# Six local layers of a hybrid transformer run as one sequence of 128-token tile steps instead of a loop of an attention phase and a feed-forward phase

## What was changed

All six layers, 96 tiles, become one sequence of tile steps, unrolled, without a barrier between. The feed-forward part of a group of four tiles is cut into four pieces which ride in the steps 7, 8, 9 and 10 after the group's first tile: normalising, gate products and GELU, up products and gating, down products and residual. Centring is one product with I - 1/128 instead of a mean product and a subtraction. The attention weighing and its division are done in two halves, so that scores and weighed values share two PSUM banks in place of four, and the layer's output product goes to the first half of the turning banks. Gate values are stored with their bias and one GELU goes over all three parts. Weights have two buffers and ScalarE's queue fetches the next layer's during a layer; the unscaled tables are fetched once a stage, and GpSimd scales each tile's [4, 64] part ahead. The opening copy of the tokens and the closing addition go.

```diff
+GROUPS = LAYERS * NG
+TILES = LAYERS * NT
+NORM_LAG, GATE_LAG, UP_LAG, DOWN_LAG = 7, 8, 9, 10
+def lagging(k, lag):
+    g, late = divmod(k - lag, 4)
+    return g if late == 0 and 0 <= g < GROUPS else None
+def local_pipeline(nc, c, lw, io, xa, xb, x):
...
+proj = ps("ll_proj", [P, 2, GW])
+ring = ps("ll_ring", [P, 2, GW])
+so = ps("ll_so", [P, 2, GW])
+ff = ps("ll_ff", [P, 2, GW])
+s_ps = so[:].rearrange("p r (a n) -> p r a n", a=PAIRS)
+o_ps = so[:, :, 0:4 * VROW].rearrange("p r (j n) -> p r j n", j=4)
+y_ps = ring[:, 0, 0:P]
...
+    steps = 4 * (GROUPS - 1) + DOWN_LAG + 1
     def pipeline(step):
-        for k in range(NT + 2):
-            step(k, k % 2, k < NT, 1 <= k <= NT, k >= 2)
+        for k in range(steps):
+            step(k, k % 2, k < TILES, 1 <= k <= TILES, 2 <= k < TILES + 2)
...
+        def take_group(g):
...
+            sp.wait_ge(y_added, 4 * g + 4)
+            if g:
+                sp.wait_ge(centered, g)
+            for rows, late in ((slice(0, HALF), 0), (slice(HALF, P), 1)):
+                at = PAD + g % NG * GW - late
+                sp.dma_start(fx[rows, :], xb[rows, at:at + GW]).then_inc(fx_ready, 16)
...
+        def turn_weights(i):
...
             pe.wait_ge(weights_ready, kc + 1)
-            for i in range(2):
-                if kc:
-                    pe.wait_ge(o_stored, 2 * (kc - 1) + i + 1)
-                turn(i, lambda p: pw[:, p].rearrange("p r n -> p (r n)"), w_turned)
-        def turn_keys():
+            if kc and i == 1:
+                pe.wait_ge(o_stored, 2 * kc)
+            if kc and i == 0:
+                pe.wait_ge(y_added, kc)
+            turn(i, lambda j: pw[:, 4 * i + j].rearrange("p r n -> p (r n)"), w_turned)
...
+        def weigh(half):
...
+            if half:
+                pe.wait_ge(out_ready, 2 * kc + 1)
+            else:
+                wait_windows(pe, kc)
+            pe.wait_ge(w_stored, 2 * kc + half + 1)
+            for p in range(4 * half, 4 * half + 4):
...
+        def center(g):
...
+            pe.wait_ge(fx_ready, 32 * (g + 1))
+            if g:
+                pe.wait_ge(h_ready, 3 * g)
+            pe.matmul(ff[:, 0, :], c.center_w[:], fx[:], start=True, stop=True).then_inc(centered, 1)
+        def variance(g):
...
+            pe.wait_ge(f_squared, g + 1)
+            if g:
+                pe.wait_ge(f_added, g)
+            pe.matmul(ff[:, 1, :], c.mean_w[:], fq[:], start=True, stop=True).then_inc(var_ready, 1)
+        def gate(g, j):
...
+            m = FF_ROWS[j]
+            if j == 0:
+                pe.wait_ge(f_scaled, g + 1)
+                pe.wait_ge(f_logged, g + 1)
+                if g % NG == 0 and g:
+                    pe.wait_ge(ffn_in, 48 * (g // NG))
+            if j == 2:
+                pe.wait_ge(gate_stored, 3 * g + 1)
+            pe.matmul(ff[0:m, 1 - j % 2, :], lw.w1[:, g // NG % 2, FF + j * P:FF + j * P + m], fn[:],
+                      start=True, stop=True).then_inc(gate_ready, 1)
+        def up(g, j):
...
+            m = FF_ROWS[j]
+            if j < 2:
+                pe.wait_ge(gate_stored, 3 * g + j + 2)
+            else:
+                pe.wait_ge(h_ready, 3 * g + 1)
+            pe.matmul(ff[0:m, j % 2, :], lw.w1[:, g // NG % 2, j * P:j * P + m], fn[:],
+                      start=True, stop=True).then_inc(up_ready, 1)
+        def down(g):
...
+            pe.wait_ge(h_ready, 3 * g + 3)
+            for j in range(3):
+                m = pe.matmul(ff[:, 1, :], lw.w2[0:FF_ROWS[j], g // NG % 2, j, :], hd[0:FF_ROWS[j], j, :],
+                              start=(j == 0), stop=(j == 2))
+            m.then_inc(down_ready, 1)
+        norm_g, gate_g = lagging(k, NORM_LAG), lagging(k, GATE_LAG)
+        up_g, down_g = lagging(k, UP_LAG), lagging(k, DOWN_LAG)
         project(0)
-        turn_weights()
         project(1)
-        turn_keys()
+        turn_weights(0)
+        turn_weights(1)
+        gate(gate_g, 0)
+        gate(gate_g, 1)
+        down(down_g)
+        up(up_g, 2)
+        turn_keys(0)
+        weigh(0)
+        turn_keys(1)
         project(2)
-        weigh()
-        turn_queries()
+        weigh(1)
+        turn_queries(0)
+        center(norm_g)
+        turn_queries(1)
         project(3)
+        variance(norm_g)
+        gate(gate_g, 2)
         project(4)
+        turn_out(0)
+        turn_out(1)
         score()
-        turn_out()
         project(5)
         write_out()
...
+    def fetch(k):
+        layer, at = divmod(k, NT)
+        to = (layer + 1) % 2
+        if layer + 1 >= LAYERS:
+            return
+        if at == 8:
+            if layer:
+                act.wait_ge(tab_ready, NT * layer)
+                act.wait_ge(f_added, NG * layer)
+            act.dma_start(lw.qk_scale[:, to].rearrange("p a d -> p (a d)"),
+                          io["l_qk_scale"][layer + 1]).then_inc(scale_in, 16)
+            act.dma_start(lw.vec[:, to], io["l_vec"][layer + 1]).then_inc(ffn_in, 16)
+        if 9 <= at < 12:
+            part = slice((at - 9) * INNER, (at - 8) * INNER)
+            if layer:
+                act.wait_ge(projected, 6 * NT * layer)
+            act.dma_start(lw.qkv[:, to, part], io["l_qkv"][layer + 1][:, part]).then_inc(qkv_in, 16)
...
+        def gelu(g):
...
+            act.preload_act_table_set("gelu_and_others")
+            act.wait_ge(gate_stored, 3 * g + 3)
+            act.activation(hd[:], hd[:], ACT.Gelu).then_inc(gelu_done, 1)
+            act.preload_act_table_set("natural_log_exp_and_others")
...
+        norm_g, gate_g = lagging(k, NORM_LAG), lagging(k, GATE_LAG)
+        square(0)
+        store_weights(0)
+        store_weights(1)
         keep_chunk(0)
-        store_weights()
         keep_chunk(1)
-        store_keys()
+        square(1)
+        store_gate(gate_g, 0)
+        store_keys(0)
+        store_keys(1)
+        store_gate(gate_g, 1)
+        square(2)
+        store_queries(0)
         keep_chunk(2)
-        store_queries()
+        store_queries(1)
+        square_centered(norm_g)
+        square(3)
+        keep_chunk(3)
+        store_gate(gate_g, 2)
+        log_variance(norm_g)
+        store_out(0)
+        store_out(1)
+        store_values(0)
+        rstd(norm_g)
+        gelu(gate_g)
+        store_values(1)
+        norms()
+        exponentials()
         keys_before()
-        keep_chunk(3)
-        store_values(0)
-        store_out()
-        norms()
-        store_values(1)
-        exponentials()
+        fetch(k)
...
+        def norm_group(g):
...
+            dve.wait_ge(rstd_ready, g + 1)
+            dve.tensor_tensor(fn[:], ff[:, 0, :], fr[:], ALU.mult).then_inc(f_normed, 1)
+            dve.wait_ge(f_normed, g + 1)
+            if g % NG == 0 and g:
+                dve.wait_ge(ffn_in, 48 * (g // NG))
+            vec = lw.vec[:, g // NG % 2]
+            dve.tensor_scalar(fn[:], fn[:], vec[:, 7:8], vec[:, 8:9],
+                              ALU.mult, ALU.add).then_inc(f_scaled, 1)
+        def multiply_gate(g, j):
...
+            m = FF_ROWS[j]
+            dve.wait_ge(gelu_done, g + 1)
+            dve.wait_ge(up_ready, 3 * g + j + 1)
+            dve.scalar_tensor_tensor(out=hd[0:m, j, :], in0=ff[0:m, j % 2, :],
+                                     scalar=lw.vec[0:m, g // NG % 2, j:j + 1], in1=hd[0:m, j, :],
+                                     op0=ALU.add, op1=ALU.mult).then_inc(h_ready, 1)
+        def add_group(g):
...
+            to = tokens_of_group(g)
+            dve.wait_ge(down_ready, g + 1)
+            dve.scalar_tensor_tensor(out=xa[:, to], in0=ff[:, 1, :],
+                                     scalar=lw.vec[:, g // NG % 2, 6:7], in1=xb[:, to],
+                                     op0=ALU.add, op1=ALU.add).then_inc(f_added, 1)
+            if g // NG == LAYERS - 1:
+                dve.wait_ge(f_added, g + 1)
+                dve.tensor_tensor(x[:, group(g % NG)], x[:, group(g % NG)], xa[:, to],
+                                  ALU.add).then_inc(x_added, 1)
+        norm_g, up_g, down_g = lagging(k, NORM_LAG), lagging(k, UP_LAG), lagging(k, DOWN_LAG)
+        add_y(k - 3)
+        norm(kb, 2, q_normed)
+        sum_squares(0)
+        norm(kb, 3, q_normed)
+        multiply_gate(up_g, 0)
+        add_group(down_g)
+        divide(0)
+        multiply_gate(up_g, 1)
+        cosine(0)
+        divide(1)
+        sum_squares(1)
+        cosine(1)
+        sum_squares(2)
+        cosine(2)
+        multiply_gate(up_g, 2)
+        sum_squares(3)
+        cosine(3)
+        clamp()
         shift()
-        if a:
-            norm(k, 0)
-            norm(k, 1)
+        norm_group(norm_g)
+        norm(k, 0, k_normed)
+        norm(k, 1, k_normed)
...
-        with nc.Fori(0, LAYERS) as layer:
-            local_attention(nc, c, lw, xa, xb, vn, fetch(ffn_weights_at(io, lw, layer)))
-            local_ffn(nc, c, lw, xb, xa, fetch(attention_weights_at(io, lw, layer + 1)))
-        add_into(nc, x[:], xa[:, PAD:PAD + T])
```

(181 more changed lines are left out.)

504 lines of the change are left out of this document (162 added, 342 removed).

## What the kernel has to compute

```python
def shift_tokens(t):
    a, s = jnp.split(t, 2, -1)
    s = jnp.pad(s, ((0, 0), (1, 0), (0, 0)))[:, :-1]
    return jnp.concatenate([a, s], -1)
...
def local_attention(q, k, v):
...
    mask = (it < jb) | (it > jb + w) | (jb == -1)
    sim = jnp.einsum('bhwie,bhwje->bhwij', bq, bk2) * QK_SCALE
    sim = jnp.where(mask, -jnp.finfo(sim.dtype).max, sim)
    attn = jax.nn.softmax(sim, -1)
    out = jnp.einsum('bhwij,bhwje->bhwie', attn, bv2)
...
def attn_layer(x, Wqkv, qs, ksc, Wo):
...
    q = l2norm(q) * qs
    k = l2norm(k) * ksc
    freqs, scale = rotary_tables(n)
    cos, sin = (jnp.cos(freqs), jnp.sin(freqs))
    q = q * cos * scale + rotate_half(q) * sin * scale
    inv = 1.0 / scale
    k = k * cos * inv + rotate_half(k) * sin * inv
    out = local_attention(q, k, v)
    out = out.transpose(0, 2, 1, 3).reshape(b, n, INNER)
    return out @ Wo

def ffn_layer(x, g, bln, W1, b1, W2, b2):
    mu = x.mean(-1, keepdims=True)
    var = ((x - mu) ** 2).mean(-1, keepdims=True)
    xn = (x - mu) / jnp.sqrt(var + 1e-05) * g + bln
    hg = xn @ W1 + b1
    a, gate = jnp.split(hg, 2, -1)
    return a * jax.nn.gelu(gate, approximate=False) @ W2 + b2
for i in range(DEPTH):
    x = attn_layer(shift_tokens(x), Wqkv[i], q_scale[i], k_scale[i], Wo[i]) + x
    x = ffn_layer(shift_tokens(x), ln_g[i], ln_b[i], W1[i], b1[i], W2[i], b2[i]) + x
return x
```

## The kernel as it stood

| | |
|---|---|
| median of 3 runs | 6586.74 us (6571.13 to 6589.6) |
| the profiled execution | 6568.73 us, span 6566.9 us |
| PE busy | 5571.7 us (85%) |
| PEld busy | 3116.8 us (47%) |
| DVE busy | 4437.3 us (68%) |
| ACT busy | 3574.2 us (54%) |
| POOL busy | 2412.3 us (37%) |
| mean granted TensorE clock | 0.927 |

### Its profile

One profiled execution on the slowest core, in us unless ns is written; L12 is line 12 of the kernel. 1 busy time (PEld: TensorE's weight loads), 2 busy tenths in 40 slices (PEclk: granted clock), 3 DMA queues, 4 the chain that ended last, 5 costly groups with the idle time before them and its releaser, 6 DMA issues. The chain is left out here.

```text
span 6566.9 us, 179034 instructions
## 1 busy us (share of the span) xinstructions
PE 5571.7 (85%) x75696; PEld 3116.8 (47%) x75696; DVE 4437.3 (68%) x6178; ACT 3574.2 (54%) x6834; POOL 2412.3 (37%) x1618
## 2 busy tenths in 40 slices
PE   8758999759878888888888885889798898888898
PEld 6324444223335555555555552333465555555554
DVE  4337654367748686767676765765778777878686
ACT  1223555226656565656566661556566666666575
POOL 3010000010007464646555551000565655656474
PEclk9879999869999999999999997999899999999999
DMA  0011110020103232222222222110232322222232
GB/s 12 10 46 26 26 26 7 4 49 16 16 29 77 70 76 71 70 77 70 77 64 83 63 84 56 20 20 1 83 91 60 87 63 84 69 77 74 73 77 76
DMA packets 208166, 353.96 MB, mean 54 GB/s; under 512 B 47028, under 2 KB 90932, under 8 KB 203220
## 3 DMA queue, kind: packets, MB, share of 16 engines
q1 hardware_dynamic: 206272, 338.73, 20.1%
q10 hardware_dynamic: 1080, 3.54, 0.3%
HBM read 110.74 MB, written 10.56 MB: 18 GB/s over the span
## 5 line engine op out<-in xcount | busy, mean ns | idle before, releaser
L939 ACT ACTIVATE ca_p<-ca_s 128x512 f32<-128x512 f32 (+3 forms) x1920 | 912.3, 533 | 925.2 <-PE ca_s L843 602.7
L1462 POOL TENSOR_TENSOR la_tm<-la_raw,l_tables 128x512 f32<-128x512 f32 x768 | 1128.5, 1470 | 754.7 <-ACT la_raw L1248 685.8
L962 DVE TENSOR_REDUCE ca_mx<-ca_a 128x1 f32<-128x1024 f32 (+7 forms) x1152 | 1012.7, 909 | 486.1 <-PE ca_a L843 297.4
L1122 PE MATMUL la_proj<-l_qkv,la_xs 128*128 128x512 f32 x2304 | 1193.2, 618 | 152.0 <-DMA la_xs<-l_xa 90.4
L1450 POOL TENSOR_TENSOR la_rp<-la_rp,la_tm 128x512 f32<-128x512 f32 x720 | 1028.3, 1438 | 13.1 <-DVE la_rp L1376 13.1
L1376 DVE TENSOR_TENSOR la_rp<-la_raw,l_tables 128x512 f32<-128x512 f32 x768 | 799.9, 1042 | 120.8 <-ACT la_raw L1248 120.4
L867 PE MATMUL ca_a<-ca_k,ca_q 128*128 128x512 bf16 (+3 forms) x1920 | 576.9, 369 | 216.3 <-DMA ca_q<-c_zero 82.4
L1013 POOL TENSOR_TENSOR l_tables<-l_tables,l_qk_scale 128x1024 f32<-128x1024 f32 x56 | 139.4, 2520 | 1659.0 <-ACTq L59 1177.2
L899 PE MATMUL ca_s<-ca_q,ca_k 128*128 128x512 bf16 (+3 forms) x1920 | 579.2, 354 | 40.5 <-DMA ca_q<-ca_mt 29.7
L1248 ACT ACTIVATE la_raw<-la_proj 128x512 f32<-128x512 f32 x768 | 477.5, 622 | 208.5 <-PE la_proj L1122 208.0
L1362 DVE TENSOR_TENSOR la_rp<-la_rp,la_rn 128x512 f32<-128x512 f32 x768 | 546.2, 770 | 11.3 <-ACT la_rn L1323 10.9
(11 more groups left out here) (234 smaller groups left out, 8553.8 us busy)
## 6 DMA issues: line engine op xcount, KB each, us to landing
la_vw<-l_vn SPq DMA_DIRECT2D x1152, 132.0 KB
la_vw<-l_vn SPq DMA_DIRECT2D x768, 66.0 KB
l_tables<-c_tables SPq DMA_DIRECT2D x14, 2048.0 KB, 11.3
l_qkv<-l_qkv SPq DMA_DIRECT2D x14, 1536.0 KB, 6.3
ca_q<-s_q SPq DMA_DIRECT2D x108, 128.0 KB
la_xs<-l_xa SPq DMA_DIRECT2D x384, 32.0 KB, 2.3
ca_k<-s_k SPq DMA_DIRECT2D x81, 128.0 KB
l_wo<-l_wo SPq DMA_DIRECT2D x14, 512.0 KB, 7.0
```

The costliest lines, as they stand in the source:

```text
L939: act.activation(pt[:, s % 3, h, off:GW], s_ps[:, k % 3, off:GW], ACT.Exp).then_inc(b_exp, 1)
L962: dve.tensor_reduce(mx[:, h, i, s:s + 1], a_ps[:, u % 2, 0:width], AX.X, ALU.max).then_inc(event_done, 1)
L1122: pe.matmul(proj[:, i % 2, :], xs[:, par, :], lw.qkv[:, i * GW:(i + 1) * GW], start=True, stop=True).then_inc(projected, 1)
L1462: m = pool.tensor_tensor(t, r, w.to_broadcast([P, 8, 2, LD // 2]), ALU.mult)
```

## Forecast, written ahead of the run

The prediction took TensorE to bound the tile steps. From 6587 us it took 588 - 60 (idle) - 72 (feed-forward waits) - 90 (fill and tail) + 14 (opening work) = 380 us, giving 6207 us, between 6080 and 6350.

## On the chip

The edit saved 4.5% of the run time.

The kernel takes 6278.73 us (median of 4, 6274.15 to 6283.8) against 6578.93 us (4 runs), a ratio of 0.9548 with an interval of 0.9519 to 0.9577: 300 us faster. 6207 us was forecast, in a range of 6080 to 6350.

The account below looks back on a forecast made before the run.

Parts of the forecast that it names:

- 588 us: All 12 layers: saving if each took a saturated 269.6 us, 49.0 less than the 318.62 us read.
- A tile step of 14.49 us: Tile pipeline: length taken for every step, 6055.08 - 6040.59; 16 steps make 231.8 us of a layer.
- The 5 us a layer for idle time: Long runs of tiles: 12 x 5 = 60 us given back, as a 240 us stretch has 13.7 us idle.
- A saturated layer of 269.6 us: Merged layer: 231.8 us of tile steps plus 37.8 us of feed-forward products (44 x 0.86).
- 11 us of losses: Each layer's part of what was given back: 60 us for idle and 72 us for feed-forward waits over 12 layers.
- The 72 us for waits around the feed-forward products: Steps carrying feed-forward work: 48 groups x 1.5 us given back for products waiting on ScalarE and VectorE.
- The 45 us a run for filling and emptying: Each run of six layers: fill and tail that remain, 2 x 45 = 90 us given back.
- idle inside long runs of tiles: Runs of tile steps: 60 us (12 x 5) given back, from 13.7 us idle in a 240 us stretch.
- the 14 us for opening work: Opening copy and table scaling that go: 14 us added to the saving.
- the chain through a step of 18.3 us: Tile steps: split weighing, shared output bank and GELU lengthen them; layer 331 us, kernel about 6710; chance of slower 0.04.
- TensorE sets the pace: Settled tile step: TensorE busy 15.98 of 16.00 us at full clock, VectorE next at 12.97.
- Fetches hide: Weight fetches: they cost no time, as DMA has a share of 0.31 there.

## Afterwards

### Why the prediction was right

**Main cause.** The kernel is 300 us faster because the tile pipeline is no longer emptied between layers. With the changed kernel's pipeline emptied at each layer's end, and the rest of the change kept, it took 6593.92 us, 1.0022 of the kernel before. The rest of the change (feed-forward pieces inside the tile steps of one layer, single tables, fused centring) thus gained nothing net of the waits that it brings and of the longer way to empty the new pipeline; how much each of these is worth is not shown. In the trace of the two stages TensorE's idle time fell by 177 us and its busy time, for the same number of matrix instructions, by 114 us, as the granted clock rose from 0.94 and 0.96 to 0.99 and 1.00. How much of the 114 us the clock accounts for is not shown: with the pipeline emptied the busy time was as long as in the kernel before (3443 against 3436 us), at a mean clock of 0.98 and 0.97. By the Trainium skill, "TensorE: Matmul & The Clock Gate", Part 1, the clock depends on how busy the engine has been, between 1.2 and 2.4 GHz; this case agrees (in the separate feed-forward stretch it was 0.87 of full speed with TensorE busy for 43 of 52 us, in settled tile steps 1.00).

**The sum.** Forecast was a saving of 588 us from saturated steps (layers in which TensorE never waits), less 60 for idle time in the run of steps, 72 for waits in steps with feed-forward work and 90 for filling and emptying the pipeline once a run, plus 14 for the opening work: 380 us. The direction, the cause and the range held; the forecast gain was 80 us too high. That it came so close is in part luck: two errors, of 91 and 166 us, partly cancel.
- *588 us* took the second run's layer of 318.6 us for all twelve. The first run's layers took 333.7 us, so the stages took 3914 us and not the 3823 that 12 x 318.6 gives. This made the forecast gain too small by 91 us; one layer was read, not all.
- *A tile step of 14.49 us* was read from one short step. Twelve settled steps of the second run take 14.90 us on average, which makes 16 steps longer by 6.6 us. The 5 us a layer for idle time, read from a longer stretch, cover most of that, and so hold little for the new pipeline.
- *A saturated layer of 269.6 us, and 11 us of losses*, 280.6 together, stood against a measured 294.9. In all the two changed stages were forecast at 3457 us (2 x (6 x 280.6 + 45)) and took 3623, 166 too little. The 72 us for waits around the feed-forward products were well sized: TensorE waited 60.6 us before the third up product and 18.5 before the variance, and with that up product later on TensorE the kernel took 64 us less. The 45 us a run for filling and emptying were right too (1811.4 - 6 x 294.9 = 42).
- *The term that failed is "idle inside long runs of tiles", 60 us.* It was read from the old step and did not contain the wait that the change itself builds: the output product shares the first turning bank with the next tile's weights. The prediction named this bank among the ways to end slower, but gave it no term in the sum. The wait is 120.7 us, and with the product in the second bank the kernel took 6169.18 us, 110 us less. With 22.8 us of waits for the stored weights and 33.9 before scores and weighing for which the trace shows no releaser, idle time of this kind is 177 us against the 60. The rest of the 166 is mostly busy time of TensorE above 269.6 us a layer and is not traced to a cause.
- *What is left.* 166 less 91 are 75 of the 80 us. Of the 14 us for opening work only 3 or 4 show outside the two stages, which is less than the difference between two profiled executions there.
- *Rival: the chain through a step of 18.3 us.* No row of the prediction shows where 18.3 comes from, and its 6710 us leave out the 90 us of filling and emptying. The step did take 18.4 us on average, but this counts the feed-forward products (2.4 us a step), which the rival added on top: it forecast 331 us a layer, and it was 294.9.
- *"TensorE sets the pace"* holds for the old step and only partly for the new. With all feed-forward work left out the kernel took 5944.01 us (one run), 335 us less, though 454 us of product time were gone; a step still took 17.0 us. With the output product in the second bank as well it took 5769.32 us, a step of 16.0. So part of the feed-forward products fill time that the new step would idle away. Why a step without them takes 16.0 us and not the 14.9 of the old second run is open: with four banks for scores and values, and the product behind the values, it took 5763.73 us, no less that can be told. VectorE was busy for 13.2 us of the old step and is for 14.7 of this one, 92% of it, which fits a step bound by VectorE, but no run shows it.
- *Fetches hide* was right: the DMA share is 0.31 and no wait for weights is among the longest.

### What to carry to other kernels

Where a loop runs over phases that each fill and drain a pipeline, price the seams first, with TensorE's lower clock in them, and price them on every repetition: here they were worth 300 us of 6579. Read the length of a step as a mean over many steps and in every repetition of the stage: here short and long steps alternated, and one run of the stage was 5% slower than the other. When a merged pipeline forces PSUM buffers together, draw for each shared bank which engine must read it out before the next write, and where that read stands in the reader's program order: one late reader cost 110 us, more than any other wait that was tested, and moving one tile to the neighbouring bank gave that back.

### What the runs showed of the hardware

The same VectorE instruction takes very different times within one kernel. Minimum, median and maximum in ns of the changed kernel's rotating product (two operands in SBUF) and of the subtraction of the maximum (scores from PSUM):

```profile
L1584 DVE TENSOR_TENSOR ll_rp<-ll_raw,ll_tab x768: 671/1159/1757, 1972.3 to 6209.2; 128x512 f32<-128x512 f32 x192
```

```profile
L1636 DVE TENSOR_TENSOR ll_p<-ll_so,ll_mx x192: 1223/1224/1226, 1994.6 to 6229.0; 128x1024 f32<-128x1024 f32 x192
```

The first spreads from 671 to 1757 ns, the second hardly (1223 to 1226). By the Trainium skill, "SBUF — State Buffer", "Who interferes with whom", a VectorE instruction with two SBUF inputs contends with a GpSimd instruction that reads SBUF, and one with at most one such input does not. The trace fits both halves. The second instruction has its scores in PSUM and stays at its length beside GpSimd. A product of two SBUF operands takes longer beside one of GpSimd's than alone:

```profile
5509.93 1.81 POOL L1724 TENSOR_TENSOR ll_rp<-ll_rp,ll_tm 128x512 f32<-128x512 f32 x1
5509.94 2.36 DVE L1615 TENSOR_TENSOR ll_rp<-ll_rp,ll_rn 128x512 f32<-128x512 f32 x2
...
5513.95 0.68 DVE L1615 TENSOR_TENSOR ll_rp<-ll_rp,ll_rn 128x512 f32<-128x512 f32 x1
```

The two took 2.36 us together with GpSimd's product running, which itself took 1.81 us where its shortest is 1.26, and the one at 5513.95 took 0.68 with GpSimd idle. So VectorE's load seems to depend on how the two engines' orders meet: the rotating product averages 1039 ns in the changed kernel and 1230 ns without the feed-forward part. No run moves GpSimd's work alone, so for these averages this is argued and not shown.
